# The queries' cosine product on GpSimd, tile 4's scores parted evenly, two groups of transposes made one

**Profile.** How to read it: one execution, slowest core, us unless ns; L and a number is a source line. 1 busy time by engine, 2 the same in 40 slices (tenths; PEclk the granted TensorE clock), 3 DMA queues, 4 the chain that set the end, 5 groups by cost and what they waited for, 6 DMA issues and landing times. The chain is left out here.

```text
span 1767.3 us, 33370 instructions
## 1 busy us (share of the span) xinstructions
PE 1694.9 (96%) x10524; PEld 1481.7 (84%) x10524; DVE 1431.5 (81%) x2945; ACT 1237.6 (70%) x2361; POOL 1134.0 (64%) x684
## 2 busy tenths in 40 slices
PE   5999999999999999999999999999999997999996
PEld 4788888888888888888888888888888886889886
DVE  4888988897889888977898889879889887677764
ACT  3777777776777777767777777777777763665663
POOL 4566666665666656666666666666666654677775
PEclk9999999999999999999999999999999999999999
DMA  4222232223222322232223222322232323123212
GB/s 143 65 61 77 73 101 61 76 73 86 66 74 73 100 67 73 73 97 73 73 73 96 73 73 73 96 73 72 72 85 72 85 73 93 46 62 94 60 31 54
DMA packets 76518, 134.23 MB, mean 76 GB/s; under 512 B 19264, under 2 KB 45888, under 8 KB 76352
## 3 DMA queue, kind: packets, MB, share of 16 engines
q1 hardware_dynamic: 74880, 130.10, 27.7%
q10 hardware_dynamic: 1472, 2.10, 0.4%
HBM read 56.36 MB, written 8.70 MB: 37 GB/s over the span
## 5 line engine op out<-in xcount | busy, mean ns | idle before, releaser
L493 ACT ACTIVATE probs<-ps_slot,neg_max 128x640 f32<-128x640 f32 (+7 forms) x512 | 378.7, 741 | 121.1 <-DVE neg_max L600 111.7
L600 DVE CUSTOM_DVE_ANT_0 ps_slot<-ps_slot,causal 128x640 f32<-128x640 f32 (+7 forms) x512 | 386.8, 756 | 58.1 <-PE ps_slot L57 57.3
L816 PE MATMUL ps_turn<-ident,probs 128*128 128x128 f32 x2304 | 338.8, 277 | 19.8 <-DVE x_t L657 6.3
L426 POOL TENSOR_TENSOR q<-rot_q,q 128x1024 fp32r<-128x1024 f32 x64 | 153.9, 2404 | 245.0 <-ACT q L510 245.0
L816 PEld LDWEIGHTS ps_turn<-ident,probs 128*128 128x128 f32 x2304 | 257.7, 141 | 51.6 <-DVE x_t L657 8.0
L55 PE MATMUL ps_slot<-k,q 128*128 128x512 f32 (+3 forms) x768 | 285.0, 371 | 2.7 <-DVE rot_q L616 1.5
L57 PE MATMUL ps_slot<-k,q 128*128 128x512 f32 (+3 forms) x768 | 267.8, 349 | 0.0
L56 PE MATMUL ps_slot<-k,q 128*128 128x512 f32 (+3 forms) x768 | 267.1, 348 | 0.0
L418 POOL TENSOR_TENSOR swapped_q<-swapped_q,rope 128x1024 f32<-128x1024 f32 x64 | 170.8, 2669 | 77.0 <-DMA swapped_q<-unrot_q 76.9
L426 POOL TENSOR_TENSOR k<-rot_k,k 128x1024 fp32r<-128x1024 f32 x64 | 153.1, 2392 | 82.3 <-ACT k L510 79.8
L527 ACT ACTIVATE pt_split<-ps_turn 128x512 fp32r<-128x512 f32 x256 | 145.2, 595 | 61.8 <-PE ps_turn L816 61.8
(11 more groups left out here) (168 smaller groups left out, 4348.6 us busy)
## 6 DMA issues: line engine op xcount, KB each, us to landing
swapped_k<-unrot_k SPq DMA_DIRECT2D x128, 256.0 KB, 3.6
swapped_q<-unrot_q SPq DMA_DIRECT2D x128, 256.0 KB, 3.7
inv_b<-inv_rows SPq DMA_DIRECT2D x64, 512.0 KB, 5.0
x_rows<-in_L_attn_x SPq DMA_DIRECT2D x8, 512.0 KB, 5.2
y_t<-y_sum SPq DMA_DIRECT2D x8, 512.0 KB, 5.2
x_rows<-y_t SPq DMA_DIRECT2D x8, 512.0 KB, 3.9
unrot_q<-in_L_attn_x SPq DMA_DIRECT2D x8, 512.0 KB, 5.4
row_b<-r_rows SPq DMA_DIRECT2D x16, 256.0 KB, 3.5
```

The source lines that it names most:

```text
L426: pool.tensor_tensor(out[:, 1, :], rot[which][:, :], f32(out[:, 0, :]), ALU.subtract)\
L493: act.activation(probs_tile(t), score_tile(name, head, i), ACT.Exp, scale=-1.0, bias=neg_max[:, head.par, t:t + 1], accum_out=sums[:, head ...
L600: dve.tensor_tensor_reduce(tile, tile, causal[:, T - WIDTH[t]:T], -1.0, UNSEEN, ALU.add, ALU.min, neg_max[:, head.par, t:t + 1]).then_inc( ...
L816: last = pe.transpose(bank[:, at:at + P], probs_tile(t)[:, j * P:(j + 1) * P], ident[:, :])
```

**Starting point.**

- time, median of 3 runs: 1767.45 us (1764.21 to 1772.24)
- profiled execution, time and span: 1769.15 us, 1767.3 us
- granted TensorE clock: 0.99
- busy: PE, DVE, ACT, POOL: 96%, 81%, 70%, 64%
- one head (start to start of the same instruction, 698.33 to 720.36 us): 22.03 us
- start to start of score matmuls of 512 columns in a row: 0.23 us
- q times cosine on DVE (L616) x64: 1.224 us each
- k times cosine on POOL (L412) x64: 2.390 us each
- wait of tile 7's scores' weight load for L616, 400 to 1200 us: 6.2 us in 35
- ScalarE's copy of q to unrot_q (L504) in the head shown: 706.86, for 1.02 us

**Reference program.**

```python
q, k, v = x @ wq, x @ wk, x @ wv            # per head
q, k = rope(q), rope(k)                     # even*cos - odd*sin, even*sin + odd*cos
s = einsum('bhid,bhjd->bhij', q, k) / 128   # causal
p = softmax(s)
y = einsum('bhij,bhjd,hdm->bim', p, v, wo)  # summed over the heads
x = layernorm(x + y)
# then a soft mixture of experts, and a second layernorm
```

**Modification.** GpSimd makes rot_q from unrot_q in SBUF between the keys' and the queries' sine products; VectorE made it from PSUM as the first thing of its step. What waited for that product before the q slot was filled again waits for the copy to unrot_q instead. Tile 4's 640 columns begin at column 192 of the slot, so that the bank border parts them 320 and 320 instead of 512 and 128. TensorE transposes the first half of tile 5 straight after tile 2, ahead of tile 4's scores, and VectorE finds tile 4's maximum after the low parts of both.

```diff
--- before.py
+++ after.py
@@ -150,6 +150,7 @@
 
 SLOT_FILLS = {"v": (0, 1), "s32": (1, 1), "k": (2, -1), "q": (3, -1), "s4": (4, 0), "s7": (5, 0),
               "s6": (6, 0), "s5": (7, 0), "s10": (8, 0)}
+SLOT_OFFSET = {"s4": 192}
 SLOT_TILES = {"s7": (7,), "s6": (6,), "s5": (5,), "s4": (4,), "s32": (3, 2), "s10": (1, 0)}
 NB_SLOT = len(SLOT_FILLS)
 
@@ -269,7 +270,8 @@
         def score_tile(name, head, i):
 
             t = SLOT_TILES[name][i]
-            return slot(name, head)[:, i * BANK:i * BANK + WIDTH[t]]
+            at = i * BANK + SLOT_OFFSET.get(name, 0)
+            return slot(name, head)[:, at:at + WIDTH[t]]
 
         def probs_tile(t):
             return probs[:, PROBS_AT[t]:PROBS_AT[t] + WIDTH[t]]
@@ -374,6 +376,7 @@
                 if is_step(head, heads - 2):
                     last = head.step(1).made()
                     sp.wait_ge(swap_landed[0], last * 32)
+                    sp.wait_ge(cos_made[0], last)
                     sp.dma_start(kept.x_row, x[0, :, :].rearrange("(t p) m -> p t m", p=P)).then_inc(ahead_landed, 16)
                     sp.wait_ge(swap_landed[1], last * 32)
                     sp.wait_ge(cos_made[1], last)
@@ -403,13 +406,14 @@
             pool.affine_select(out=causal[:, T - P:T], in_=causal[:, T - P:T], compare_op=ALU.is_ge, fill=MASKED,
                                base=0, pattern=[[-1, P]], channel_multiplier=1).then_inc(consts, 1)
 
-            def mul_cos_k(head):
+            def mul_cos(which, head):
                 if not head.live():
                     return
                 if head.step(-1).live():
-                    wait_apart(pool, lo_made[1], head.step(-1).made(), pool_ticks)
-                wait_apart(pool, raw_made[1], head.made(), pool_ticks)
-                pool.tensor_tensor(rot[1][:, :], unrot[1][:, :], kept.rope[:, 0, :], ALU.mult).then_inc(cos_made[1], 1)
+                    wait_apart(pool, lo_made[which], head.step(-1).made(), pool_ticks)
+                wait_apart(pool, raw_made[which], head.made(), pool_ticks)
+                pool.tensor_tensor(rot[which][:, :], unrot[which][:, :], kept.rope[:, 0, :], ALU.mult)\
+                    .then_inc(cos_made[which], 1)
 
             def mul_sin(which, head):
                 if not head.live():
@@ -443,8 +447,9 @@
 
             def step(head):
                 before, after = head.step(-1), head.step(1)
-                mul_cos_k(after)
+                mul_cos(1, after)
                 mul_sin(1, after)
+                mul_cos(0, after)
                 mul_sin(0, after)
                 split_lo(1, after)
                 split_lo(0, after)
@@ -476,8 +481,9 @@
 
             first = Head(0, 0, heads)
             pool.wait_ge(rope_landed, 32)
-            mul_cos_k(first)
+            mul_cos(1, first)
             mul_sin(1, first)
+            mul_cos(0, first)
             mul_sin(0, first)
             split_lo(1, first)
             split_lo(0, first)
@@ -607,14 +613,6 @@
                     dve.wait_ge(exped[t], head.made())
                 dve.reciprocal(inv[:, head.par, :], sums[:, head.par, :]).then_inc(inverted, 1)
 
-            def mul_cos_q(head):
-                if not head.live():
-                    return
-                dve.wait_ge(raw_made[0], head.made())
-                if head.step(-1).live():
-                    dve.wait_ge(lo_made[0], head.step(-1).made())
-                dve.tensor_tensor(rot[0][:, :], slot("q", head), kept.rope[:, 0, :], ALU.mult).then_inc(cos_made[0], 1)
-
             def rotate_add(which, head):
                 if not head.live():
                     return
@@ -669,16 +667,15 @@
 
             def step(head):
                 before, after = head.step(-1), head.step(1)
-                mul_cos_q(after)
                 invert(before)
                 if is_step(head, heads - 1):
                     dve.wait_ge(ahead_landed, 32)
                     dve.wait_ge(tokens_turned, 1)
                     dve.tensor_tensor(kept.res, token_slot.rearrange("p (t m) -> p t m", m=D), kept.x_row,
                                       ALU.add).then_inc(tokens_added, 1)
-                rowmax("s4", head)
                 turn("2", before)
                 turn("5a", before)
+                rowmax("s4", head)
                 if is_step(head, heads):
                     dve.wait_ge(normed, 1)
                     for t in range(NT):
@@ -752,8 +749,6 @@
             dve.tensor_tensor(kept.x_t[0][:, 1, :], both_y, f32(kept.x_t[0][:, 0, :]), ALU.subtract).then_inc(first_x_lo, 1)
             split_w("q", WQ_HI, WQ_LO, 1.0 / P)
             first = Head(0, 0, heads)
-            dve.wait_ge(rope_landed, 32)
-            mul_cos_q(first)
             dve.wait_ge(wvo_hi, 1)
             dve.tensor_tensor(wvo_part(1), both_y, f32(wvo_part(0)), ALU.subtract).then_inc(wvo_lo, 1)
             rotate_add(1, first)
@@ -797,8 +792,10 @@
                 q, k = qk[head.par]
                 for i, t in enumerate(SLOT_TILES[name]):
                     rows = slice(t * P, (t + 1) * P)
-                    for c0 in range(0, WIDTH[t], BANK):
-                        cols = slice(c0, min(c0 + BANK, WIDTH[t]))
+                    room = BANK - SLOT_OFFSET.get(name, 0)
+                    for cols in (slice(0, min(room, WIDTH[t])), slice(room, WIDTH[t])):
+                        if cols.start >= cols.stop:
+                            continue
                         last = matmul_split(pe, score_tile(name, head, i)[:, cols], q[:, 0, rows], q[:, 1, rows],
                                             k[:, 0, cols], k[:, 1, cols], True, True)
                 last.then_inc(filled[name], 1)
@@ -871,7 +868,6 @@
                     turn("5b", before, ("6b", before))
                 free_slot(exped[5], before)
                 if head.live() and not before.live():
-                    pe.wait_ge(cos_made[0], head.made())
                     pe.wait_ge(raw_made[0], head.made())
                 project_v(before)
                 if is_step(head, heads - 1):
@@ -906,6 +902,7 @@
                         last = pe.transpose(se_slot[:, c * P:(c + 1) * P], kept.se_row[:, c, :], ident[:, :])
                     last.then_inc(se_turned, 1)
                 turn("2", before, ("4a", before))
+                turn("5a", before, ("7a", before))
                 if head.live():
                     pe.wait_ge(lo_made[1], head.made())
                     pe.wait_ge(lo_made[0], head.made())
@@ -913,8 +910,7 @@
                 if is_step(head, heads - 1):
                     pe.wait_ge(tokens_added, 1)
                 scores("s4", head)
-                turn("5a", before, ("7a", before))
-                free_slot(cos_made[0], after)
+                free_slot(raw_made[0], after)
                 scores("s7", head)
                 turn("3", before, ("2", before))
                 turn("10", before, ("5a", before))
```

**Estimate beforehand.** The prediction took TensorE to bound this part: 0.1 us a head left of 0.3 us saved, plus about 0.1 us of transposes' waits, made 0.2 us by 62 heads, 12 us, giving 1755 us, range 1738 to 1779.

**Outcome.** Slower: a run takes 0.63% more time than it did.

The kernel became slower: 1779.33 us median of 6 runs (1776.20 to 1783.17) against 1767.45 us, ratio 1.0063 with a 95% interval of 1.0043 to 1.0082. The kernel before ran six times too (1764.21 to 1772.24). The forecast was 1755 us.

What follows compares the result with a forecast made beforehand.

Steps and rivals of the forecast that it cites:

- TensorE bounds this part and other engines matter only through its waits: In a 22.03 us turn TensorE hardly rests; the other engines matter only through what it waits for.
- The parting saves 0.10 us: Tile 4's scores on TensorE: six matmuls of 320 columns should take 0.88 us instead of 0.98.
- the grouping 0.1: Grouping TensorE's transposes drops one change to scores, saving about 0.1 us by the longer step after such a change.
- the earlier start of tile 7's scores 0.1: Tile 7's scores no longer wait for VectorE's product with the cosine, only for ScalarE's copy, saving another 0.1 us.
- Most of it is lost to tile 4's later exp, 0.1 us comes back: Tile 4's exp starts near 710.4 instead of 710.06; tile 6's scores start near 711.3 instead of 711.40, leaving 0.1 us.
- Short waits of the transposes for the keys' add go, another 0.1 us: The keys' add ending near 716.8 instead of 717.74 takes away short waits of the transposes, about 0.1 us a head.
- VectorE comes in between GpSimd's two products, and the keys' add ends earlier than in the head shown: The new product lies across the keys' add; if VectorE comes in next, the add ends near 716.8 instead of 717.74.
- The rest is off the path, and of GpSimd's 2.4 us more only the keys' add is touched: The rest and VectorE's freed 1.22 us are off the path; GpSimd's extra 2.4 us lies across the keys' add.
- A head takes 22.03 us: The turn length from which the prediction argued, with TensorE hardly resting in it.
- the forecast gain of 0.2 us a head: Sum of 0.1 us left from TensorE's savings and about 0.1 us from the transposes' short waits, per head.
- The same for 62 heads: The gain of 0.2 us was multiplied by 62 heads to 12 us, giving 1755 us.
- The strongest way to the other side: GpSimd's products leave VectorE no place, the add ends at 719.2, tile 6's transposes wait over 1 us a head; some 1830 us.

**Why the prediction was wrong: GpSimd became a link of the chain that sets the head.**

The main cause: the queries' cosine product, 2.40 us on GpSimd, went into a chain that closes on itself once a head, and made it 21.95 us long in every head, where half of the heads had been quicker. Before, heads were of two kinds: where VectorE's add of the keys began ahead of GpSimd's sine product of q, the add took 1.22 us and an ordinary head about 21.73; where it began behind, 3.40 us and about 22.0. It runs from the keys' projection over ScalarE's copy and the swap by DMA to GpSimd's sine product of k, cosine product of q, sine product of q and low half of k, then VectorE's add of the queries, v's low half, and the next projection. In the trace after, none of its links leaves a gap. The 32 quick heads lose 11.4 us together, and the others gain 0.1. With the product cut to 64 columns the kernel took 1760.32 us instead of 1779.33; with the low half of k cut instead, another link of the chain, 1762.76; with GpSimd's addition of a head's output to their sum cut instead, just as long but no link, 1780.88. So it is the place of the work in the chain, not GpSimd's load, that costs. Nor is it VectorE's load: VectorE stood idle for 3.0 us in a head after. The move alone, with order and parting of before, took 1783.53 us, 0.83% over the kernel before.

Point by point:

- *TensorE bounds this part and other engines matter only through its waits.* This failed. After the change the head is as long as GpSimd's chain, and TensorE's savings are absorbed: with the product moved, parting tile 4 evenly or not gave 1783.57 and 1783.53 us.
- *The parting saves 0.10 us, the grouping 0.1, the earlier start of tile 7's scores 0.1.* The work did shrink so: from the first of the seven transposes to the end of tile 7's scores 3.05 us, where it was 3.40.
- *Most of it is lost to tile 4's later exp, 0.1 us comes back.* The mechanism was right, the size too high: the exp started 0.39 us later, not 0.34, and tile 6's scores came 4.09 us after the first transpose instead of 4.10, so nothing came back. This wasn't what made the kernel slower: the wait stays in the kernel with the short product, which is 0.56% faster than before, and is gone from the one with the move alone, which is 0.83% slower.
- *Short waits of the transposes for the keys' add go, another 0.1 us.* They went: from 400 to 1200 us the transposes' weight loads waited 4.7 us in 19 for what VectorE does behind that add, and 2.4 us in 6 after. But of the ordinary heads only the slow ones had them, and those got only from about 22.0 to 21.95 us.
- *VectorE comes in between GpSimd's two products, and the keys' add ends earlier than in the head shown.* Right against that head: the add waits for the product and ends at 723.26, 9.47 us after the first transpose, where the head that the prediction read had 10.44. Against the quick heads, where it took 1.22 us, it ends later.
- *The rest is off the path, and of GpSimd's 2.4 us more only the keys' add is touched.* Here the prediction failed. It followed the product only to the keys' add. That add now pushes the sine product of q to 3.38 us, the low half of k starts the moment that ends, and the queries' add, held back by this low half, lasts 2.50 us instead of 1.97 in the median. Counted from v's low half, the queries' add ends at 20.02 us after. In a slow head before it ended at 20.07, as the low half of k waited there for the late keys' add: GpSimd's idle time of 2.35 us ahead of this low half took up the product, which cost nothing. In a quick head before it ended at 19.01, and there was no such idle time: the product put 1.0 us into the chain.
- *A head takes 22.03 us.* One head was taken for all. Before, ordinary heads took about 21.73 us (15 of them) or about 22.0 (22); against the first kind 21.95 is a loss of 0.22 us, and the forecast gain of 0.2 us a head was counted from the slow kind, which gained less than 0.1.
- *The same for 62 heads.* The heads at and behind the load of the next x carry 8.3 of the 11.3 us. Where GpSimd begins a new pass of the loop, a head took 22.90 us instead of 21.22. GpSimd stands idle there for 1.94 us for no wait that the trace shows, but it did for 2.01 us before too. What differs is the sine product of k: it begins 9.67 us after v's low half, where it was 8.86 before and is 8.49 in an ordinary head after, and with no gap left behind it the whole chain is as late. The keys' swap, which it waits for, landed at 8.84 us instead of 8.70; the rest of the delay isn't settled, and with the product cut short it was there too (9.52 us). Timelines of GpSimd there after and before, and of VectorE's add of the queries after and before:

```profile
445.09 2.39 POOL L415 TENSOR_TENSOR rot_k<-unrot_k,rope 128x1024 f32<-128x1024 f32 x1 [1.94 <-issue]
448.46 2.41 POOL L422 TENSOR_TENSOR swapped_k<-swapped_k,rope 128x1024 f32<-128x1024 f32 x1 [0.98 <-DMA swapped_k<-unrot_k]
```

```profile
441.40 2.40 POOL L412 TENSOR_TENSOR rot_k<-unrot_k,rope 128x1024 f32<-128x1024 f32 x1 [2.01 <-issue]
443.88 2.40 POOL L418 TENSOR_TENSOR swapped_k<-swapped_k,rope 128x1024 f32<-128x1024 f32 x1
```

```profile
456.91 3.06 DVE L621 TENSOR_TENSOR rot_q<-rot_q,swapped_q 128x1024 f32<-128x1024 f32 x1
```

```profile
452.63 1.48 DVE L623 TENSOR_TENSOR rot_q<-rot_q,swapped_q 128x1024 f32<-128x1024 f32 x1
```

Counted from v's low half of the head before (438.79 after, 435.02 before), that add ended at 21.18 us instead of 19.09; in an ordinary head after it ended at 20.02.

- *The strongest way to the other side was that VectorE gets no turn between the two products, 1830 us.* It did get its turn: the keys' add lasted 3.32 us at most between 300 and 1300 us, too short for two products of 2.4 us and the add; the slowdown came by another way, and the range of 1738 to 1779 ended 0.3 us short of it.

GpSimd's product cost 1.96 times VectorE's (2.40 to 1.224 us). The Trainium skill, GPSIMD Engine Reference, section "Elementwise — side-by-side cycle accounting", gives a ratio of 1.96 for an fp32 add of 2048 elements; this case's trace agrees, for a product of 1024.

Not settled: what holds the kernels with a cut link at 21.74 us a head, the same as the quick heads of before. Tile 6's wait for tile 4's exp, 0.34 us a head, stands in both of them and not in the quick heads, where TensorE has 0.35 us more to do; that the one makes up for the other is argued, and no run took the wait away with a link cut. Nor is it settled what the new order of the turns is worth.

**What to carry to other kernels.**

Work moved to an engine with idle time is free only if that idle time isn't in a chain that returns to the same point one step later: write the links of that chain with their durations and look ahead of each for a gap that could take the work up, before counting what the relieved engine saves. Read the period and the gaps of all steps, not of one, since a race of 0.1 us can make two kinds of them, and look by themselves at the steps with a load or the start of a loop pass, where slack is spent first. Once another chain sets the period, savings on the busiest engine show in its timeline and not in the time.

**What the runs showed of the hardware.**

VectorE's add with both operands in SBUF and GpSimd's instruction of the same kind don't run side by side; whichever comes second waits for the whole of the first. An add of 1.22 us lasted 2.68 when it began 0.81 us into a GpSimd product of 2.41, and the next GpSimd product, already due, took 3.38 us instead of 2.40: it waited 1 us for the add that had come in between. Before, a lead of 0.07 us was enough for the product to hold the add (3.40 us), and one of 0.10 us for the add to hold the product (3.38 us). VectorE's product out of PSUM and SBUF kept its 1.224 us in all 64 heads. The Trainium skill, SBUF — State Buffer, section "Who interferes with whom", says that a VectorE instruction with two SBUF inputs contends with a GpSimd instruction that reads SBUF, that the port pair they share is an exclusive lock, and that issue order decides who blocks; the trace agrees. Of two GpSimd products in a row the second let the waiting VectorE add go first, as the prediction's sum assumed; what it didn't count is that this second product then pays 1 us.
